# Flamingo block, second attention: where group 0's first two score chunks stand among the query projections

**Trace summary.** One profiled execution on the slowest core, in us unless ns is written; L12 is line 12 of the kernel. 1 busy time (PEld: TensorE's weight loads), 2 busy tenths in 40 slices (PEclk: granted clock), 3 DMA queues, 4 the chain that ended last, 5 costly groups with the idle time before them and its releaser, 6 DMA issues.

```text
span 791.6 us, 16261 instructions
## 1 busy us (share of the span) xinstructions
PE 743.7 (94%) x6156; PEld 569.0 (72%) x6156; DVE 561.9 (71%) x916; ACT 355.5 (45%) x652; POOL 325.2 (41%) x251
## 2 busy tenths in 40 slices
PE   5799999999999999789999999999999999999896
PEld 3687777777885558667777777777777777777584
DVE  4898798779762756864964964965955956947866
ACT  5566756675644323344344333443443533523322
POOL 2646654665461314452443434424424523423012
PEclk9899999999999999999999999999999999999999
DMA  8342112211147020210310310310301300200002
GB/s 308 133 140 80 42 37 79 79 41 38 55 135 189 0 75 0 81 53 1 108 53 1 106 53 0 112 47 17 133 9 36 123 0 31 75 0 28 1 1 107
DMA packets 35410, 51.63 MB, mean 65 GB/s; under 512 B 5675, under 2 KB 17963, under 8 KB 35379
## 3 DMA queue, kind: packets, MB, share of 16 engines
q1 hardware_dynamic: 35235, 50.93, 19.6%
q10 hardware_dynamic: 144, 0.29, 0.1%
HBM read 40.73 MB, written 10.49 MB: 65 GB/s over the span
## 4 chain that ended last, share of the span: by engine, by line
PE 25%; issue 25%; POOL 12%; DVE 6%; ACT 1%; POOLq 0%; DVEq 0%; ACTq 0%
PE ffn_eff_ps L89 8%; PE att_a_ps L89 6%; POOL ffn_b_all L1413 6%; PE f_out_ps L950 4%; POOL att_wql L1221 3%; POOL g_wol L1419 3%; PE f_t_ps L1691 1%; PE f_ax_ps L941 1%; DVE ffn_kern L1497 1%; PE f_out_ps L957 1%; DVE g_smax L1505 1%; DVE ffn_kern L1507 1%; PE f_axT_ps L1155 1%; ACT ffn_b_all L1303 1%; DVE ffn_lora L1480 1%
## 5 line engine op out<-in xcount | busy, mean ns | idle before, releaser
L1413 POOL TENSOR_TENSOR ffn_b_all<-ffn_b_all,att_sinq 128x512 f32<-128x512 f32 x64 | 89.3, 1400 | 188.4 <-ACT ffn_b_all L1303 188.4
L1480 DVE TENSOR_TENSOR ffn_lora<-ffn_b_all 128x512 f32<-128x512 f32 x64 | 59.6, 932 | 24.2 <-POOL ffn_b_all L1413 24.1
L1419 POOL TENSOR_TENSOR g_wol<-att_wo_land,g_woh 128x512 fp32r<-128x512 f32 x28 | 39.5, 1439 | 64.8 <-ACT g_woh L1309 64.8
L1328 ACT ACTIVATE g_oh<-f_t_ps 128x512 fp32r<-128x512 f32 x28 | 16.7, 597 | 108.9 <-PE f_ax_ps L1691 108.7
L434 POOL TENSOR_TENSOR ffn_b_all<-ffn_b_all,a_srec 128x1504 f32<-128x1504 f32 x16 | 43.5, 2719 | 51.5 <-DVE a_srec L496 51.5
L1303 ACT ACTIVATE ffn_b_all<-att_a_ps 64x512 f32<-64x512 f32 x64 | 38.0, 593 | 38.9 <-DVE ffn_lora L1480 20.4
L89 PE MATMUL ffn_eff_ps<-g_woh,g_ol 128*128 128x512 f32 x112 | 45.3, 405 | 8.7 <-DVE ffn_b_all L1468 6.9
L1303 ACT ACTIVATE ffn_b_all<-ffn_eff_ps 64x512 f32<-64x512 f32 x64 | 38.0, 594 | 34.3 <-PE ffn_eff_ps L89 27.6
L89 PE MATMUL att_a_ps<-att_xTh,att_wql 128*128 128x512 f32 x128 | 51.2, 400 | 2.0 <-POOL att_wql L1221 1.2
L89 PE MATMUL ffn_eff_ps<-att_xTh,att_wql 128*128 128x512 f32 x128 | 52.4, 409 | 0.6 <-DVE ffn_b_all L1468 0.6
L1314 ACT ACTIVATE ffn_kern<-ffn_kern 128x512 f32<-128x512 f32 x32 | 20.2, 632 | 71.8 <-DVE ffn_kern L1507 71.5
(11 more groups left out here) (229 smaller groups left out, 2032.4 us busy)
## 6 DMA issues: line engine op xcount, KB each, us to landing
att_wq_land<-in_wq SPq DMA_DIRECT2D x8, 1024.0 KB, 6.1
att_wo_land<-in_wo SPq DMA_DIRECT2D x8, 1024.0 KB, 5.4
k_scratch<-ffn_kern SPq DMA_DIRECT2D x8, 512.0 KB, 2.6
v_scratch<-a_vrow SPq DMA_DIRECT2D x8, 512.0 KB, 3.2
att_kT<-k_scratch SPq DMA_DIRECT2D x8, 512.0 KB, 3.8
att_vr<-v_scratch SPq DMA_DIRECT2D x8, 512.0 KB, 3.3
a_ctx_t<-in_ctx SPq DMA_DIRECT2D x8, 256.0 KB, 2.9
a_land<-in_wk SPq DMA_DIRECT2D x8, 256.0 KB, 3.1
```

The costliest lines, as they stand in the source:

```text
L1328: act.activation(oh[:, :, :, b], o_ps[b], ACT.Copy).then_inc(s["ohi"], 2)
L1413: pool.tensor_tensor(t, t, sinq[:].rearrange("p (o q) -> p o q", o=1).broadcast_to([P, D // SEQ, SEQ]), ALU.mult).then_inc(s["qsin"], 1)
L1419: pool.tensor_tensor(low[:, h], wo_land[:, h], high[:, h].bitcast(F32), ALU.subtract)\
L1480: dve.tensor_tensor(qT[:, half * 8:half * 8 + 8, h, :], qcos[:, i % 2].rearrange(per_seq, q=SEQ), qsw[:, i % 2].rearrange(per_seq, q=SEQ), ...
```

**Starting point.**

| what | value |
|---|---|
| median of 3 runs | 794.33 us (794.03 to 796.29) |
| profiled execution | 793.5 us, span 791.6 us |
| mean granted TensorE clock | 0.993 |
| TensorE busy | 743.7 us (94%) |
| VectorE busy | 561.9 us (71%) |
| ScalarE busy | 355.5 us (45%) |
| GpSimd busy | 325.2 us (41%) |

**Computes.**

```python
q = (query @ wq).reshape(bs, s, N_Q_HEADS, D_K).transpose(0, 2, 1, 3)
...
q = _rope(q)
...
scores = jnp.einsum('bhgqd,bhkd->bhgqk', qg, k) / scale
masked = jnp.where(mask[:, None, None].astype(bool), scores, -1000000000.0)
w = jax.nn.softmax(masked, axis=-1)
out = jnp.einsum('bhgqk,bhkd->bhgqd', w, v)
...
return out @ wo
```

**Change tried.** TensorE runs the scores of group 0's chunks 0 and 1 between its projections 5 and 6 (counted from 0), where they stood behind projection 7. VectorE takes the limit of chunk 0 behind the cosine of tile 7, the limit of chunk 1 behind the rotation of tile 7, and then both chunks' maxima and subtractions, ahead of the limit of chunk 2. The groups after the first keep their order. The helpers move out of `group` and get the group as an argument, unchanged otherwise.

```diff
@@ -1490,36 +1490,36 @@
             def stat(t, c):
                 return t[:, 2 * c:2 * c + 2].rearrange("p t n -> p (t n)")
 
+            def limit(g, c):
+                dve.wait_ge(s["score"], CH * g + c + 1)
+                for t in range(2):
+                    last = dve.tensor_tensor(
+                        S[:, 2 * c + t], s_ps[c % 2][:, t * 2 * P:(t + 1) * 2 * P].rearrange("p (h n) -> p h n", h=2),
+                        cap[:, 2 * c + t].rearrange("p b k -> p (b k)").rearrange("p (o n) -> p o n", o=1)
+                        .broadcast_to([P, 2, P]), ALU.min)
+                last.then_inc(s["cap"], 1)
+
+            def less_max(g, c):
+                dve.wait_ge(s["cap"], CH * g + c + 1)
+                dve.tensor_reduce(stat(smax, c), chunk(c), AX_X, ALU.max).then_inc(s["mx"], 1)
+                dve.wait_ge(s["mx"], CH * g + c + 1)
+                dve.tensor_tensor(chunk(c), chunk(c), rows(smax, c), ALU.subtract).then_inc(s["sub"], 1)
...
 
                 after(dve, s["t"], PAIRS * g)
-                limit(0)
-                limit(1)
-                less_max(0)
-                limit(2)
-                less_max(1)
-                limit(3)
-                normalise(0)
+                if late(g):
+                    limit(g, 0)
+                    limit(g, 1)
+                    less_max(g, 0)
+                limit(g, 2)
+                if late(g):
+                    less_max(g, 1)
+                limit(g, 3)
+                normalise(g, 0)
                 if late(g):
                     add(g - 1, PAIRS - 2)
-                less_max(2)
-                normalise(1)
+                less_max(g, 2)
+                normalise(g, 1)
                 if late(g):
                     add(g - 1, PAIRS - 1)
                 if late(g) and q:
-                    normalise(2)
+                    normalise(g, 2)
                     cosine(g + 1, 0)
...
@@ -1626,6 +1628,11 @@
                     rotate(0, i - 1)
                 if i < QT:
                     cosine(0, i, first=True)
+                if i >= QT - 1:
+                    limit(0, i - QT + 1)
+                if i == QT:
+                    less_max(0, 0)
+                    less_max(0, 1)
                 if i == 0:
                     feed.low(dve, PAIRS - 1)
                 if i == 2:
@@ -1663,9 +1670,9 @@
                     pe.wait_ge(s["qcos"], i - 1)
                 att.q_tile(pe, bank("q", i, first)[:], i, xTh, xTl)
 
-            def group(g, q=True):
+            def scores(g, chunks):
                 pe.wait_ge(s["k_in"], 16 * g + 16)
-                for c in range(CH):
+                for c in chunks:
                     if c % 2 == 0:
                         pe.wait_ge(s["qrot"], QT * g + GH * (1 + c // 2))
                     if c < 2:
@@ -1682,6 +1689,10 @@
                                                      qT[:, n, 2 * h + side, :], kT[:, n * SEQ:n * SEQ + SEQ],
                                                      start=True, stop=True)
                     last.then_inc(s["score"], 1)
+
+            def group(g, q=True):
+                scores(g, range(0 if late(g) else 2, CH))
+
                 def attend(t):
                     if not q or t % 2 == 0:
                         pe.wait_ge(s["pt"], PAIRS * g + t + (2 if q else 1))
@@ -1766,6 +1777,8 @@
             for i in range(2, QT):
                 if i == GH:
                     feed.ready(pe, PAIRS)
+                if i == QT - 2:
+                    scores(0, range(2))
                 project_q(0, i, first=True)
             group(0)
             with pe.Fori(1, GROUPS - 1) as g:
```

More of the change, by code:

```diff
@@ new lines, in less_max, with total @@
+            def less_max(g, c):
[3 more added lines that the diff above has]
+                dve.tensor_tensor(chunk(c), chunk(c), rows(smax, c), ALU.subtract).then_inc(s["sub"], 1)
+            def total(g, c):
+                dve.wait_ge(s["expd"], CH * g + c + 1)
+                dve.tensor_reduce(stat(ssum, c), chunk(c), AX_X, ALU.add).then_inc(s["ssum"], 1)
+                dve.wait_ge(s["ssum"], CH * g + c + 1)
+                dve.reciprocal(stat(srec, c), stat(ssum, c)).then_inc(s["srec"], 1)
@@ L1523, in out_low, with weights, normalise @@
+            def weights(g, c):
+                dve.wait_ge(s["srec"], CH * g + c + 1)
+                dve.tensor_tensor(chunk(c), chunk(c), rows(srec, c), ALU.mult).then_inc(s["norm"], 1)
+            def normalise(g, c):
+                total(g, c)
+                weights(g, c)
+            def group(g, q=True):
                 def out_low(t):
@@ L1561, in group @@
                     cosine(g + 1, 0)
-                less_max(3)
+                less_max(g, 3)
                 if not (late(g) and q):
-                    normalise(2)
+                    normalise(g, 2)
                 if not q:
@@ L1569, in group @@
                     rotate(g + 1, 0)
-                    total(3)
+                    total(g, 3)
                     cosine(g + 1, 2)
-                    weights(3)
+                    weights(g, 3)
                     rotate(g + 1, 1)
                 else:
-                    normalise(3)
+                    normalise(g, 3)
                     for i in range(AHEAD if q else 0):
```

**Predicted.** TensorE sets the end over most of the span, but VectorE's chain does at the second attention's start. Scores moved ahead cost 2.08 us, one limit saves 0.7: 794.3 + 1.4 = 795.7 us, range 793.6 to 797.8.

**Effect.** New time over old: 1.0042, so close to no change.

The changed kernel took 796.94 us (median) against 793.21 us for the kernel before, each over 20 runs: ratio 1.0042, 95% interval 1.0033 to 1.0052, so slower by about 3.3 us (2.6 to 4.1; the two medians by themselves lie 3.7 us apart). The profiled execution took 798.7 us, its span 796.9 us.

A forecast was written before the change was run, and what follows sets the result against it.

The forecast's parts named there:

- the path: Start of second attention: later projections 6 and 7 delay the last rotation, then VectorE's chain, then the first output projection.
- the sum: Whole kernel: 794.3 us plus 1.4 us of delay in VectorE's chain gives 795.7 us.
- within 0.3%: Whole kernel's time: the changed kernel stays within 0.3% of the kernel before; most likely case, chance 0.76.
- slower by more: Whole kernel's time: the changed kernel is slower by more than 0.3%; chance 0.18.
- TensorE's wait for that rotation stays: TensorE behind projection 7: it still waits for group 0's last rotation, only with no scores left in front of the wait.
- VectorE is relieved of one limit, about 0.7 us: VectorE, start of second attention: one limit, half of 1.33 us for four halves, now fits beside the last sine.
- So VectorE's chain is later by 2.08 - 0.7 = 1.4 us: VectorE, start of second attention: 2.08 us of scores moved ahead, less the limit's 0.7 us, delays its chain 1.4 us.
- I expect that to pass through: From VectorE's chain to the output projection: the 1.4 us delay arrives there.
- The other side that the forecast allowed for: Rotation (1.67 us) and first output projection (4.41 us) lose nothing: 1.0 and 1.7 us come back, about 793.0 us.

**Why the prediction had the direction and not the size.**

The forecast was slower by 1.4 us, 795.7 us with a range of 793.6 to 797.8, and most likely within 0.3%. Measured: 796.94 us, slower by 3.3 us or 0.42% (0.33 to 0.52). The direction and the path held, the sum was too small, and the chance of 0.76 given to "within 0.3%" stood on that sum; what came was "slower by more", given 0.18. That 796.94 us lies inside the range is in part luck: the sum started from 794.3 us, the median of three runs, and over 20 runs the kernel before took 793.21 us; the same range around that would have ended at 796.7 us.

**The main cause: TensorE was given 2.08 us of scores where it was back to back, ahead of the work that everything waited for.** Group 0's last query tile is on the path (projection 7, swap, sine, rotation, then VectorE's softmax, then GpSimd's low half of wo), and the scores stood behind it, in a time when TensorE waits anyway. With the scores ahead of projection 6, the last rotation started 2.26 us later, counted in each trace from the first matmul of projection 2, which the change does not touch: 2.02 us of scores and 0.22 us by which projection 6 grew (2.94 for 2.72 us). Putting only the scores back brought 793.23 us, ratio 0.9995; putting only VectorE's order back left 797.81 us, ratio 1.0047.

**"TensorE's wait for that rotation stays"**, without costing more, held: ahead of the scores of chunks 2 and 3 TensorE was idle for 4.48 us, with only the low-clock score matmuls (3.62 for 2.09 us) and a wait of 0.39 us behind it, where it had idled 3.17 and 1.19 us.

**"VectorE is relieved of one limit, about 0.7 us"** held: the limit ran between the last cosine and the last rotation. It needed nothing of TensorE's new order; with the scores put back it ran there too.

**"So VectorE's chain is later by 2.08 - 0.7 = 1.4 us" is the step that failed**: a term was missing, the collisions of VectorE's subtractions with GpSimd. The chain came 2.63 us later at group 1's first rotation. The forecast had taken the rotation's 1.67 us for a loss that might vanish; it is a collision with GpSimd, it stayed, and VectorE's new order lengthened one more collision and added another. In the kernel before, the limit of chunk 2 stood between the first two maxima, and the second subtraction started at 327.94 us, behind the end, at 327.77, of the four subtractions in which GpSimd makes the low half of group 1's wq. In the changed kernel both maxima stand directly behind the rotation and one more limit is gone from ahead of them, so both subtractions fall into that work of GpSimd, 5.88 us from 324.34 us on: 1.62 and 1.05 us for 0.95 and 0.69. That is 1.03 us: 2.26 - 0.7 + 1.03 = 2.6. With GpSimd's low half all but left out of both kernels, rotation and subtractions took 0.69 us each and the two kernels were 1.53 us apart at that point, not 2.63. The reductions beside the same GpSimd work stayed at 0.67 us and the limits at 0.37 us a half.

The Trainium skill, "SBUF — State Buffer", section "SBUF: two separate sides", says that GpSimd and VectorE share a pair of ports as an exclusive lock, and that a VectorE operation with two SBUF inputs is among those that block against a GpSimd operation reading SBUF. The traces agree: the rotation and the subtraction read two operands from SBUF and were held up by 0.98, 0.93 and 0.36 us, the limit (one operand in PSUM) and the reduction (one operand) were not.

**"I expect that to pass through"** (the delay, to the output projection) held, but behind that projection it shrank. Of 2.6 us at the start of the first output projection 1.9 us were left where the last group's v is loaded, about 421 us behind projection 2, in two traces of each kernel. The first output projection ran at a lower granted clock in both traces of the kernel before (4.41 and 4.34 us for twelve matmuls that took 2.7 to 3.1 at full clock) and not in those of the changed kernel, where the lower clock fell on scores that TensorE would have waited behind. The other side that the forecast allowed for, a first output projection at full clock, thus came, without the shorter rotation, and paid back 0.7 us and not 1.7: it was 1.4 us shorter, and TensorE then waited 0.60 us for VectorE's cosine. With VectorE's order put back alone the first output projection took 4.60 us at a lower clock, and nothing was paid back: 2.27 us at its start, 2.20 us at the last load of v.

So up to the last load of v the forecast was short by 0.5 us: 0.2 us of projection 6 and 1.0 us of collisions more, 0.7 us of clock less. Most of the miss lies behind that point.

**What stays open** is that rest, 3.3 - 1.9 = 1.4 us, with an interval of 0.7 to 2.2. In both traces of the changed kernel the last update of x came another 1.6 to 1.9 us later, counted from that load, the last matmuls running at a granted clock of 0.76 where both traces of the kernel before had 1.00. That is the right size. But the same slow end stood in the traces of two variants that took no longer than the kernel before (793.23 us with the scores put back, 793.66 us with GpSimd's low half all but left out of the changed kernel), so it is shown in single executions and not as a lasting cost of the change. The mean granted clock of whole executions does not settle it: it was about 0.990 over the changed kernel's 20 and 0.990 to 0.991 over two sets of the kernel before (22 and 25), with single executions from 0.981 to 0.995, while such an end would lower it by only about 0.002 (an estimate: 0.24 over 7 of 797 us).

**What to carry to other kernels.**

Work that fills an engine's wait is free only behind what the wait hangs on: before you move it ahead, follow the chain, and if the engine is back to back at the new place, the whole path behind pays (2.08 us moved, 2.26 us paid). Where an instruction is slower than its kind in the same trace (1.67 against 0.69 us), look for what another engine did at that time before you count on it staying or going, and when you reorder, ask which instructions will now stand beside that work.

**What the runs showed of the hardware that was not expected.**

- The wait of a VectorE operation for GpSimd is worth more than the operation: a subtraction of 0.69 us took 1.62 us, a rotation 1.67 us, beside four GpSimd subtractions that took 5.88 us together; with GpSimd's work cut to 8 columns all were back at 0.69 us.
- The place of the granted clock's falls differed with the order of work, and came again in the second trace of either order. At the start of the second attention TensorE idled 3.17 us in the kernel before and ran its next score matmuls in 2.09 us, and the first output projection later in 4.41 us; in the changed kernel it idled 4.48 us, took 3.62 us for the same scores and about 3.0 us for that projection. So which matmuls ran slowly changed between the two, and with it whether that cost anything. The length of the idle time does not tell which: with the scores put back alone TensorE idled only 2.45 us and took 3.49 us for those scores, at a granted clock of 0.58, where the kernel before ran them at 1.00 behind 3.17 us. What decides it is not shown.
